# Dense matmuls of a two-layer attention kernel: 512 columns in two places of an eight, or 256 columns in four

## The chip, the cores and the metric

The kernel runs on one core of a Trainium2 chip. The metric is the time of one execution in microseconds (us) on the device; shorter is better.

## What is computed

Two attention layers in a row over an image batch x of 8 images, 256 channels and 32 x 32 positions (1024 tokens). The reference, cut to what matters (layer 1 is the same with its own weights and no qkv bias):

```python
xn = group_norm(x, 32 groups) * gamma + beta
qkv = einsum('bchw,oc->bohw', xn, w_qkv) + b_qkv            # 8 heads of 32 channels: q, k, v
m = softmax(einsum('bhcs,bhct->bhst', q * scale, k * scale), axis=-1)
a = einsum('bhst,bhct->bhcs', m, v)
x = x + einsum('bchw,oc->bohw', a, w_proj) + b_proj
```

All of it is in float32.

## The kernel before, in words

**Blocks and slots.** Each of the two layers has 8 images, so there are 16 blocks. The 8 heads of a block are taken in two groups of 4 (g = 0 and 1), and a block with one group of heads is a slot: 32 slots, numbered n, with g = n % 2. A slot has 64 units: 2 halves of 512 query tokens, times 8 tiles of 128 key tokens, times 4 heads. Eight successive units make an "eight" here, and a unit's place in it is u % 8.

**What a unit does.** The softmax needs the maximum of each query's scores, and the scores are computed twice. `scores_for_max` (L421) computes a tile of scores with queries on partitions into one of three PSUM banks ps_m; VectorE reduces it to its maximum (L708). After each eighth tile VectorE also makes a negated maximum of the row (L716), and SyncE's queue writes it by four DMAs into an extra row of the query operand (L300). `scores_t` (L396) computes the transposed tile into one of three banks ps_t, with that row as one more contraction row, so that ScalarE's exponential (L631) gives the shifted weights pt. L421 runs 40 units (AHEAD) ahead of L396. TensorE issues in unit u: `scores_t(u)`, `dense(u)`, `scores_for_max(u)`, then what belongs to that unit alone.

**What stands in single units.** At u % 8 == 3 (PV_AT) TensorE multiplies the weights of the last two key tiles with V, four heads side by side on 32 output columns each: `weighted_values`, L442, two tiles or 16 matmul records in a block. At u = 11 and 43 the sums of the weights (`sums`, L456) stand ahead of that block; POOL adds up most of the weight tiles for them (L876). VectorE divides after the sums (`divide`, L749 to L765). In slots with g = 1, VectorE takes channel statistics of a later block at u = 23, 26, 28 and 33 (L741), and TensorE the group statistics (`group_stats`, L487) at u = 51, behind weighted values; ScalarE copies their result to gm (L656), and `scores_t` of unit 54 waits for gm_done.

**The dense work.** The projections for other slots are spread over the units: `project_qk` (L464, queries and keys of a later slot), `project_v` (L472, V of the next block) and `project_out` (L479, output of the block before). A step is one PSUM bank ps_d of 128 x 512, with a contraction over 256 channels in two parts (kt = 0, 1). `dense_at(u)` says which step and part stand in unit u: DENSE_AT = (6, 9) puts part 0 of step s at unit 8 s + 6 and part 1 at 8 s + 9, which is place 1 of the next eight. In a slot, steps 0 to 3 are output pieces (g = 0) or V pieces (g = 1), steps 4 to 7 queries and keys. Part 0 first waits until the bank of the step before has been read. Queries, keys and output take one matmul of 512 columns in a part; V takes two of 256 columns.

**Who empties the bank.** One unit after part 1 (LATER), ScalarE writes the rounded high part of queries or keys (L650), and one unit later VectorE the rest (L725). V (L733) and output (L775) are read by VectorE one unit after part 1. All of these stand ahead of that unit's own maximum or behind its exponential, in program order.

**Waits between engines.** L421 of unit u waits for the maximum of unit u - 3, or for what a sums bank needs (L404 to L419). L396 of unit u waits for the exponential of unit u - 3 (L384 to L392). `sums` waits for POOL's additions and for the maximum of unit u - 2. The order on each engine is the program's order, written out by these loops; ScalarE, VectorE and POOL run it as a loop of four slots (`run_slots`), TensorE has all slots unrolled (`write_slots`).

In the trace each float32 matmul of a projection, of weighted values or of the sums shows as two records (L479 runs 128 times in the program, and 256 records stand in the trace); the score matmuls have operands of type float32r and show as one.

Of the kernel before, what the change touches and what calls it, by code (L numbers as in the profile page):

```python
# [36 lines left out]
P = 128  # L37
# [24 lines left out]
DENSE_AT = (6, 9)  # L62
# [86 lines left out]
def dense_at(u, later=0):  # L149


    v = u - later - DENSE_AT[0]
    step, part = divmod(v, 2 * HG)
    if part not in (0, DENSE_AT[1] - DENSE_AT[0]):
        return None, None
    return step, int(part > 0)


def attention_layers(nc, x, w_qkv, w_proj, pars, bias_v, bias_proj, ident_in, group_in, out):
    nc.disable_value_cache = True  # L160
    ctx = ExitStack()
    with ctx:
# [217 lines left out]
        def _(pe):  # L380
# [79 lines left out]
            def project_qk(g, parity, r, kt, bank=ps_d):  # L460

                which, hf = r // NH, r % NH
                c = which * C + g * P
                mm = pe.matmul(bank[:, :], wq[:, kt, c:c + P], xn[parity][:, kt, hf * HALF:(hf + 1) * HALF],  # L464
                               start=(kt == 0), stop=(kt == CT - 1))
                if kt == CT - 1:
                    mm.then_inc(qk_ready, 1)

            def project_v(parity, r, t, bank=ps_d):

                for kt in range(CT):
                    mm = pe.matmul(bank[:, t * C:(t + 1) * C], xn[parity][:, kt, (2 * r + t) * P:(2 * r + t + 1) * P],  # L472
                                   wq[:, kt, 2 * C:3 * C], start=(kt == 0), stop=(kt == CT - 1))
                if t == 1:
                    mm.then_inc(v_ready, 1)

            def project_out(piece, kt):
                hf, ct = piece // CT, piece % CT
                mm = pe.matmul(ps_d[:, :], wp[:, kt, ct * P:(ct + 1) * P],  # L479
                               att[:, kt, hf * HALF:(hf + 1) * HALF], start=(kt == 0), stop=(kt == CT - 1))  # L480
                if kt == CT - 1:
# [62 lines left out]
            def slot(s, first=False, has_next=True, has_second=True, has_third=True):  # L544
                prev = None if first else Slot(s.n - 1, s.j - (1 - s.g), (s.phase + 3) % 4)
                for u in range(UNITS):
                    scores_t(s, u, has_third)
                    dense(s, u, first, has_next, has_second)
# [8 lines left out]
                    if u % (PV_TILES * HG) == PV_AT:  # L557
                        for done in range(u // HG - PV_TILES, u // HG):
                            if done >= 0:
                                weighted_values(s, done // NT, done % NT)  # L560
                            elif not first:
                                weighted_values(prev, NH - 1, NT + done)
                    if s.g == 1 and has_third and u == GN_AT:
# [11 lines left out]
            for r in range(4):  # L575
                for kt in range(CT):
                    project_qk(0, 0, r, kt, start_banks[r])
            for r in range(4):

                pe.wait_ge(qkl_done, r + 1)  # L580
                for t in range(2):
                    project_v(0, r, t, start_banks[r])
# [6 lines left out]
            for w in range(AHEAD):  # L589
                scores_for_max(-1, 1, w - AHEAD + UNITS)  # L590
                if w % MAX_GROUP == 0 and w // MAX_GROUP < 4:
# [4 lines left out]
                    for kt in range(CT):  # L596
                        project_qk(1, 0, r, kt)
# [5 lines left out]
            for piece in range(CT, CT * NH):  # L603
# [5 lines left out]
                for kt in range(CT):  # L609
                    project_out(piece, kt)  # L610
# [338 lines left out]
```

## Time and profile before

| What | us |
|---|---|
| median of 3 runs | 2149.19 (2148.03 to 2149.98) |
| the profiled execution | 2149.15 |
| its span, from the first to the last instruction | 2147.4 |
| PE busy | 2092.4 (97%) |
| POOL busy | 1791.0 (83%) |
| DVE busy | 1696.5 (79%) |
| ACT busy | 1238.8 (58%) |
| PEld busy (weight loads, beside PE) | 1160.0 (54%) |

PE is TensorE's matmul, PEld its weight load, DVE is VectorE, ACT ScalarE, SP SyncE. L12 is line 12 of the kernel. A row of a timeline gives the start in us from the span's start, the length, engine, line, operation, the tiles written and read, their shapes and how many instructions in a row it stands for; in brackets the time that the engine sat idle before it and what ended that. Matmuls overlap in the records: the start of the next one tells the pitch better than a record's length. An eight is told by the blocks of L442 or by the L396 behind them.

### The profile page before, as it was taken

To read this page: it belongs to the slowest core of one execution; us is meant where nothing else is said; L and a number is where in the kernel's file an instruction comes from. 1 tells how busy PE (TensorE), PEld (TensorE's weight loads), DVE (VectorE), ACT (ScalarE), POOL (GpSimd) and SP (SyncE) were. 2 spreads that over 40 slices of the span, in tenths; PEclk is the share of its full clock that TensorE was granted. 3 is DMA by queue.
4 is the path that set the end of the run, shared out by engine and by line. 5 is a ranking of instruction groups with operands and counts; after the bars stand their busy time and mean duration, and the time that the engine had idled before them with its cause. 6 is when DMAs were issued, how large, how long until landed. Compare 5 with 4: busy or idle time off the path is not lost.

```text
span 2147.4 us, 37263 instructions
## 1 busy us (share of the span) xinstructions
PE 2092.4 (97%) x10552; PEld 1160.0 (54%) x10552; DVE 1696.5 (79%) x2896; ACT 1238.8 (58%) x2321; POOL 1791.0 (83%) x567
## 2 busy tenths in 40 slices
PE   5999999999999999999999999999999999999998
PEld 3455555555555555555555555555555555556542
DVE  3878888788887888887887888878887788888881
ACT  2355656566565665656565565655656556565654
POOL 2398988888887988978988888978889889889895
PEclk8799999999999999999999999999999999999999
DMA  4333243322334233244322434223343222433211
GB/s 125 60 57 63 61 100 80 92 44 59 84 80 100 62 68 65 65 100 99 85 50 52 98 79 99 55 56 70 80 99 75 70 56 60 99 80 80 54 27 40
DMA packets 208741, 157.04 MB, mean 73 GB/s; under 512 B 166528, under 2 KB 166784, under 8 KB 208512
## 3 DMA queue, kind: packets, MB, share of 16 engines
q1 hardware_dynamic: 208512, 154.48, 32.0%
q8 instruction: 84, 1.38, 0.3%
q14 instruction: 145, 1.19, 0.2%
HBM read 36.39 MB, written 16.78 MB: 25 GB/s over the span
## 4 chain that ended last, share of the span: by engine, by line
PE 90%; POOL 4%; issue 2%; DVE 2%; SPq 1%; ACT 1%; DMA 1%; DVEq 0%; ACTq 0%; POOLq 0%
PE ps_t L396 23%; PE ps_m L421 21%; PE ps_v L442 21%; PE ps_d L464 10%; PE ps_m L456 6%; PE ps_d L479 5%; PE ps_d L472 5%; POOL acc L876 3%; DVE raw_max L708 1%; SPq L290 1%; ACT pt L631 0%; DMA qs<-neg_max 0%; PE ps_m L464 0%; DMA par<-pars_dram 0%; PE ps_t L487 0%
## 5 line engine op out<-in xcount | busy, mean ns | idle before, releaser
L631 ACT ACTIVATE pt<-ps_t 128x512 f32<-128x512 f32 x2048 | 1110.2, 599 | 835.2 <-PE ps_t L396 823.5
L708 DVE TENSOR_REDUCE raw_max<-ps_m 128x1 f32<-128x512 f32 x2048 | 1316.8, 685 | 304.7 <-PE ps_m L421 265.2
L876 POOL TENSOR_TENSOR acc<-acc,pt 128x2048 f32<-128x2048 f32 x317 | 1450.7, 4576 | 32.7 <-POOL gn_c L861 5.5
L421 PE MATMUL ps_m<-ks,qs 96*128 96x512 f32 x2048 | 994.1, 487 | 14.4 <-DVE raw_max L708 13.2
L396 PE MATMUL ps_t<-qs,ks 97*128 97x512 f32 x2048 | 842.9, 413 | 13.1 <-ACT pt L631 11.7
L396 PEld LDWEIGHTS ps_t<-qs,ks 97*128 97x128 f32 x2048 | 389.7, 190 | 379.3 <-ACT pt L631 158.6
L876 POOL TENSOR_TENSOR acc<-pt 128x2048 f32<-128x2048 f32 x64 | 292.7, 4573 | 264.8 <-ACT pt L631 264.8
L421 PEld LDWEIGHTS ps_m<-ks,qs 96*128 96x128 f32 x2048 | 391.8, 191 | 193.2 <-DVE raw_max L708 115.0
L442 PE MATMUL ps_v<-pt,v 128*32 128x512 f32 x4096 | 492.7, 597 | 0.0
L464 PE MATMUL ps_d<-xn,wq 128*128 128x512 f32 x500 | 263.6, 611 | 5.8 <-ACT xn L663 5.8
L442 PEld LDWEIGHTS ps_v<-pt,v 128*32 128x32 f32 x4096 | 119.5, 109 | 250.4 <-issue 171.0
L479 PE MATMUL ps_d<-att,wp 128*128 128x512 f32 x256 | 130.8, 593 | 3.8 <-DVE att L764 2.9
L472 PE MATMUL ps_d<-wq,xn 128*128 128x256 f32 x488 | 125.1, 378 | 0.0
L464 PEld LDWEIGHTS ps_d<-xn,wq 128*128 128x128 f32 x500 | 98.1, 197 | 31.5 <-issue 11.0
L472 PEld LDWEIGHTS ps_d<-wq,xn 128*128 128x128 f32 x488 | 92.3, 189 | 17.5 <-issue 0.5
L753 DVE STREAM_TRANSPOSE turned<-ps_m 128x512 f32<-128x512 f32 x64 | 45.9, 717 | 40.4 <-PE ps_m L456 38.8
L716 DVE TENSOR_REDUCE neg_max<-raw_max 128x4 fp32r<-128x8 f32 x256 | 41.4, 162 | 41.3 <-DVE raw_max L708 40.2
L456 PE MATMUL ps_m<-pt,ones 128*32 128x512 f32 x536 | 71.6, 607 | 0.3 <-DVE raw_max L708 0.2
L456 PE MATMUL ps_m<-acc,ones 128*32 128x512 f32 x512 | 68.6, 595 | 0.0
L725 DVE SCALAR_TENSOR_TENSOR stage_ql<-ps_d,par,stage_qh 128x512 fp32r<-128x512 f32 x63 | 47.3, 751 | 21.0 <-ACT stage_qh L650 15.0
L479 PEld LDWEIGHTS ps_d<-att,wp 128*128 128x128 f32 x256 | 48.6, 191 | 17.5 <-issue 5.2
L775 DVE SCALAR_TENSOR_TENSOR res<-ps_d,bp,res 128x512 f32<-128x512 f32 x64 | 47.5, 743 | 12.2 <-PE ps_d L479 12.2
(49 smaller groups left out, 540.2 us busy)
## 6 DMA issues: line engine op xcount, KB each, us to landing
ks<-stage_kh SPq DMA_DIRECT2D x256, 128.0 KB, 2.4
qs<-stage_qh SPq DMA_DIRECT2D x256, 128.0 KB, 2.4
ks<-stage_kl SPq DMA_DIRECT2D x128, 128.0 KB, 2.4
qs<-stage_ql SPq DMA_DIRECT2D x128, 128.0 KB, 2.5
qs<-neg_max SPq DMA_DIRECT2D x1024, 0.5 KB, 2.0
xn<-x_dram SPq DMA_DIRECT2D x16, 512.0 KB, 4.5
res<-x_dram SPq DMA_DIRECT2D x16, 512.0 KB, 4.5
between<-res SPq DMA_DIRECT2D x32, 256.0 KB, 2.3
```

What stands on the lines that cost most here:

```text
L396: pe.matmul(ps_t[score_bank(s.g, u)][:, :], ks[s.qk][0:KROWS + 1, h, t * P:(t + 1) * P], qs[s.qk][0:KROWS + 1, h, hf * HALF:(hf + 1) * HAL ...
L421: pe.matmul(ps_m[max_bank(u)][:, :], qs[b][0:KROWS, h, c:c + P], ks[b][0:KROWS, h, kf * HALF:(kf + 1) * HALF], start=True, stop=True).then ...
L442: mm = pe.matmul(ps_v[HD * h:HD * (h + 1), :], v[s.v][:, t, c:c + HD], pt[t % 4][:, h, :], start=(t == 0), stop=(t == NT - 1))
L456: mm = pe.matmul(ps_m[bank][HD * h:HD * (h + 1), :], ones[:, :], tile[:, h, :], start=(k == 0), stop=(k == len(tiles) - 1))
L464: mm = pe.matmul(bank[:, :], wq[:, kt, c:c + P], xn[parity][:, kt, hf * HALF:(hf + 1) * HALF], start=(kt == 0), stop=(kt == CT - 1))
L472: mm = pe.matmul(bank[:, t * C:(t + 1) * C], xn[parity][:, kt, (2 * r + t) * P:(2 * r + t + 1) * P], wq[:, kt, 2 * C:3 * C], start=(kt == ...
L479: mm = pe.matmul(ps_d[:, :], wp[:, kt, ct * P:(ct + 1) * P], att[:, kt, hf * HALF:(hf + 1) * HALF], start=(kt == 0), stop=(kt == CT - 1))
L631: act.activation(pt[t % 4][:, h, :], ps_t[score_bank(s.g, u)][:, :], ACT.Exp, scale=SCALE).then_inc(exp_done, 1)
L708: dve.tensor_reduce(raw_max[:, e % 2, t, kf:kf + 1], ps_m[max_bank(u)][:, :], AX.X, ALU.max)\
L725: dve.scalar_tensor_tensor(out=lo[:, cols], in0=bank[:, :], scalar=par[:, parity, 4 + 2 * which + g:5 + 2 * which + g], in1=hi[:, cols].bi ...
L775: dve.scalar_tensor_tensor(out=r, in0=ps_d[:, :], scalar=bp[:, ct:ct + 1], in1=r, op0=ALU.add, op1=ALU.add).then_inc(proj_done, 1)
L876: pool.tensor_tensor(acc[hf][:, :, :], a[:, :, :], pt[t % 4][:, :, :], ALU.add).then_inc(pool_added, 1)
```

## The change

A part of a dense step becomes one matmul of 256 columns. A step has four parts: column halves k = 0, 1, and in each the two contraction parts kt = 0, 1. DENSE_AT = (3, 5, 7, 9): part 0 stands at place 3 of an eight, behind the block of weighted values there (and, at u = 51 with g = 1, ahead of the group statistics); parts 1 and 2 at places 5 and 7; part 3 at place 1 of the next eight, where part 1 stood before. Part 0's waits move with it. The readers of the bank stay one and two units after the last part. V's four matmuls are the same as before, each now in a place of its own. The calls at the start and the tail run all four parts in a row.

```diff
--- before.py
+++ after.py
@@ -59,7 +59,9 @@
 LATER = 1
 PV_AT = 3
 PV_TILES = 2
-DENSE_AT = (6, 9)
+DENSE_AT = (3, 5, 7, 9)
+PARTS = len(DENSE_AT)
+COLS = HALF // NH
 SUMS_AT = 11
 ROWS_AT = 7
 STATS_AT = (23, 26, 28, 33)
@@ -149,11 +151,9 @@
 def dense_at(u, later=0):
 
 
-    v = u - later - DENSE_AT[0]
-    step, part = divmod(v, 2 * HG)
-    if part not in (0, DENSE_AT[1] - DENSE_AT[0]):
-        return None, None
-    return step, int(part > 0)
+    step, v = divmod(u - later - DENSE_AT[0], 2 * HG)
+    at = v + DENSE_AT[0]
+    return (step, DENSE_AT.index(at)) if at in DENSE_AT else (None, None)
 
 
 def attention_layers(nc, x, w_qkv, w_proj, pars, bias_v, bias_proj, ident_in, group_in, out):
@@ -457,28 +457,31 @@
                                        start=(k == 0), stop=(k == len(tiles) - 1))
                 mm.then_inc(sum_ready, 1)
 
-            def project_qk(g, parity, r, kt, bank=ps_d):
+            def project_qk(g, parity, r, part, bank=ps_d):
 
                 which, hf = r // NH, r % NH
-                c = which * C + g * P
-                mm = pe.matmul(bank[:, :], wq[:, kt, c:c + P], xn[parity][:, kt, hf * HALF:(hf + 1) * HALF],
+                k, kt = part // CT, part % CT
+                c, tok = which * C + g * P, hf * HALF + k * COLS
+                mm = pe.matmul(bank[:, k * COLS:(k + 1) * COLS], wq[:, kt, c:c + P], xn[parity][:, kt, tok:tok + COLS],
                                start=(kt == 0), stop=(kt == CT - 1))
-                if kt == CT - 1:
+                if part == PARTS - 1:
                     mm.then_inc(qk_ready, 1)
 
-            def project_v(parity, r, t, bank=ps_d):
-
-                for kt in range(CT):
-                    mm = pe.matmul(bank[:, t * C:(t + 1) * C], xn[parity][:, kt, (2 * r + t) * P:(2 * r + t + 1) * P],
-                                   wq[:, kt, 2 * C:3 * C], start=(kt == 0), stop=(kt == CT - 1))
-                if t == 1:
+            def project_v(parity, r, part, bank=ps_d):
+
+                t, kt = part // CT, part % CT
+                mm = pe.matmul(bank[:, t * C:(t + 1) * C], xn[parity][:, kt, (2 * r + t) * P:(2 * r + t + 1) * P],
+                               wq[:, kt, 2 * C:3 * C], start=(kt == 0), stop=(kt == CT - 1))
+                if part == PARTS - 1:
                     mm.then_inc(v_ready, 1)
 
-            def project_out(piece, kt):
+            def project_out(piece, part):
                 hf, ct = piece // CT, piece % CT
-                mm = pe.matmul(ps_d[:, :], wp[:, kt, ct * P:(ct + 1) * P],
-                               att[:, kt, hf * HALF:(hf + 1) * HALF], start=(kt == 0), stop=(kt == CT - 1))
-                if kt == CT - 1:
+                k, kt = part // CT, part % CT
+                tok = hf * HALF + k * COLS
+                mm = pe.matmul(ps_d[:, k * COLS:(k + 1) * COLS], wp[:, kt, ct * P:(ct + 1) * P],
+                               att[:, kt, tok:tok + COLS], start=(kt == 0), stop=(kt == CT - 1))
+                if part == PARTS - 1:
                     mm.then_inc(proj_ready, 1)
 
             def group_stats(j, bank):
@@ -545,7 +548,8 @@
                 prev = None if first else Slot(s.n - 1, s.j - (1 - s.g), (s.phase + 3) % 4)
                 for u in range(UNITS):
                     scores_t(s, u, has_third)
-                    dense(s, u, first, has_next, has_second)
+                    if u % (PV_TILES * HG) != PV_AT:
+                        dense(s, u, first, has_next, has_second)
                     if has_next or AHEAD + u < UNITS:
                         scores_for_max(s.n, s.qk, u)
 
@@ -560,6 +564,7 @@
                                 weighted_values(s, done // NT, done % NT)
                             elif not first:
                                 weighted_values(prev, NH - 1, NT + done)
+                        dense(s, u, first, has_next, has_second)
                     if s.g == 1 and has_third and u == GN_AT:
 
                         pe.wait_ge(exp_done, UNITS * s.n + u - 1)
@@ -573,13 +578,13 @@
             pe.wait_ge(wproj_loaded, 16)
             pe.wait_ge(xn_done, CT * NH)
             for r in range(4):
-                for kt in range(CT):
-                    project_qk(0, 0, r, kt, start_banks[r])
+                for part in range(PARTS):
+                    project_qk(0, 0, r, part, start_banks[r])
             for r in range(4):
 
                 pe.wait_ge(qkl_done, r + 1)
-                for t in range(2):
-                    project_v(0, r, t, start_banks[r])
+                for part in range(PARTS):
+                    project_v(0, r, part, start_banks[r])
             pe.wait_ge(gm_done, 1)
             group_stats(1, ps_v)
 
@@ -593,8 +598,8 @@
                     if r:
 
                         pe.wait_ge(qkl_done, 4 + r)
-                    for kt in range(CT):
-                        project_qk(1, 0, r, kt)
+                    for part in range(PARTS):
+                        project_qk(1, 0, r, part)
             write_slots(slot)
             last = plain(SLOTS - 1)
             for done in range(NT - PV_TILES, NT):
@@ -606,8 +611,8 @@
                 if piece == CT:
 
                     pe.wait_ge(norm_done, NH * SLOTS)
-                for kt in range(CT):
-                    project_out(piece, kt)
+                for part in range(PARTS):
+                    project_out(piece, part)
 
 
         @block.scalar
...
@@ -675,9 +680,9 @@
                     step, part = dense_at(u, LATER)
-                    if part == 1 and step < 0 and has_next and not first:
+                    if part == PARTS - 1 and step < 0 and has_next and not first:
...
```

The same replacement of `part == 1` by `part == PARTS - 1` stands in the other places where ScalarE and VectorE read the bank.

## Rows read from the trace of the kernel before

**Rows 1.** The page, part 1: busy time, share, instructions by engine.
```profile
PE 2092.4 (97%) x10552; PEld 1160.0 (54%) x10552; DVE 1696.5 (79%) x2896; ACT 1238.8 (58%) x2321; POOL 1791.0 (83%) x567
```

**Rows 2.** The page, part 4: the chain that ended last, shares by engine.
```profile
PE 90%; POOL 4%; issue 2%; DVE 2%; SPq 1%; ACT 1%; DMA 1%; DVEq 0%; ACTq 0%; POOLq 0%
```

**Rows 3.** PE timeline, 902.3 to 911 us: start, length, line, tiles, count.
```profile
902.40 0.50 PE L396 MATMUL ps_t<-qs,ks 97*128 97x512 f32 x1
...
903.67 1.02 PE L464 MATMUL ps_d<-xn,wq 128*128 128x512 f32 x2
...
904.76 0.40 PE L396 MATMUL ps_t<-qs,ks 97*128 97x512 f32 x1
...
907.50 0.40 PE L396 MATMUL ps_t<-qs,ks 97*128 97x512 f32 x1
907.74 0.39 PE L421 MATMUL ps_m<-ks,qs 96*128 96x512 f32 x1
908.06 1.92 PE L442 MATMUL ps_v<-pt,v 128*32 128x512 f32 x16
909.92 0.50 PE L396 MATMUL ps_t<-qs,ks 97*128 97x512 f32 x1
```

**Rows 4.** PEld timeline, 902.3 to 911 us; brackets: idle before, releaser.
```profile
902.40 0.19 PEld L396 LDWEIGHTS ps_t<-qs,ks 97*128 97x128 f32 x1 [0.84 <-ACT pt L631]
902.51 0.19 PEld L421 LDWEIGHTS ps_m<-ks,qs 96*128 96x128 f32 x1
...
907.50 0.19 PEld L421 LDWEIGHTS ps_m<-ks,qs 96*128 96x128 f32 x1
908.06 0.16 PEld L442 LDWEIGHTS ps_v<-pt,v 128*32 128x32 f32 x8 [0.36 <-ACT pt L631]
```

**Rows 5.** DVE timeline, 902.3 to 911 us.
```profile
903.17 1.29 DVE L708 TENSOR_REDUCE raw_max<-ps_m 128x1 f32<-128x512 f32 x2 [0.66 <-PE ps_m L421]
904.96 1.29 DVE L708 TENSOR_REDUCE raw_max<-ps_m 128x1 f32<-128x512 f32 x2 [0.50 <-PE ps_m L421]
906.41 0.16 DVE L716 TENSOR_REDUCE neg_max<-raw_max 128x4 fp32r<-128x8 f32 x1 [0.16 <-DVE raw_max L708]
906.67 1.89 DVE L708 TENSOR_REDUCE raw_max<-ps_m 128x1 f32<-128x512 f32 x3
908.68 0.75 DVE L725 SCALAR_TENSOR_TENSOR stage_kl<-ps_d,par,stage_kh 128x512 fp32r<-128x512 f32 x1
```

**Rows 6.** PE timeline, 1053 to 1060.3 us: sums, then V projection.
```profile
1053.93 0.39 PE L421 MATMUL ps_m<-ks,qs 96*128 96x512 f32 x1
1054.32 1.06 PE L456 MATMUL ps_m<-pt,ones 128*32 128x512 f32 x8
...
1059.17 1.03 PE L472 MATMUL ps_d<-wq,xn 128*128 128x256 f32 x4
...
1060.27 0.40 PE L396 MATMUL ps_t<-qs,ks 97*128 97x512 f32 x1
```

**Rows 7.** DVE timeline, 1053 to 1060.3 us: maxima before the sums.
```profile
1052.88 1.29 DVE L708 TENSOR_REDUCE raw_max<-ps_m 128x1 f32<-128x512 f32 x2
```

**Rows 8.** PEld timeline, 1067.9 to 1071.5 us: eight with channel statistics.
```profile
1070.30 0.19 PEld L396 LDWEIGHTS ps_t<-qs,ks 97*128 97x128 f32 x1
1070.94 0.19 PEld L421 LDWEIGHTS ps_m<-ks,qs 96*128 96x128 f32 x1 [0.45 <-DVE raw_max L708]
1071.36 0.16 PEld L442 LDWEIGHTS ps_v<-pt,v 128*32 128x32 f32 x8 [0.24 <-ACT pt L631]
```

**Rows 9.** DVE timeline, 1004.5 to 1007.6 us: late negated maximum.
```profile
1005.91 0.16 DVE L716 TENSOR_REDUCE neg_max<-raw_max 128x4 fp32r<-128x8 f32 x1 [0.54 <-DVE raw_max L708]
```

**Rows 10.** DVE timeline, 913 to 918.4 us: the loop turns.
```profile
917.13 1.89 DVE L708 TENSOR_REDUCE raw_max<-ps_m 128x1 f32<-128x512 f32 x3 [3.03 <-issue]
```

**Rows 11.** PEld timeline, 1095.3 to 1099.4 us: group statistics.
```profile
1097.55 0.30 PEld L487 LDWEIGHTS ps_t<-channel_mv,group 128*128 128x128 f32 x2 [0.84 <-ACT pt L631]
...
1099.03 0.19 PEld L396 LDWEIGHTS ps_t<-qs,ks 97*128 97x128 f32 x1 [0.49 <-ACT gm L656]
```

More of the change, by code:

```diff
@@ L677, in slot @@
                     step, part = dense_at(u, LATER)
-                    if part == 1 and step < 0 and has_next and not first:
+                    if part == PARTS - 1 and step < 0 and has_next and not first:
                         qk_high(s.n + 1, 1 - s.g, s.v if s.g == 0 else 1 - s.v, 3)
-                    if part == 1 and step >= 4 and has_second:
+                    if part == PARTS - 1 and step >= 4 and has_second:
                         qk_high(s.n + 2, s.g, 1 - s.v, step - 4)
@@ L780, in slot @@
                     step, part = dense_at(u, LATER)
-                    if part == 1 and 0 <= step < 4:
+                    if part == PARTS - 1 and 0 <= step < 4:
                         if s.g == 0 and not first:
@@ L785, in slot @@
                             v_out(s.j + 1, 1 - s.v, step)
-                    if part == 1 and not has_next and LAST_OUT <= step < LAST_OUT + CT:
+                    if part == PARTS - 1 and not has_next and LAST_OUT <= step < LAST_OUT + CT:
                         project_out(s.j, step - LAST_OUT)
                     step, part = dense_at(u, 2 * LATER)
-                    if part == 1 and step < 0 and has_next and not first:
+                    if part == PARTS - 1 and step < 0 and has_next and not first:
                         qk_low(s.n + 1, 1 - s.g, s.v if s.g == 0 else 1 - s.v, 3)
-                    if part == 1 and step >= 4 and has_second:
+                    if part == PARTS - 1 and step >= 4 and has_second:
                         qk_low(s.n + 2, s.g, 1 - s.v, step - 4)
```

## The prediction, made before the changed kernel had run

> **What bounds the kernel now.** I read the page's busy shares first, then the chain that ended last, then timelines of single eights. An eight is the stretch of eight units between two blocks of weighted values. TensorE is busy 97% of the span [rows 1] and 90% of the last chain runs through it [rows 2]: time lost on TensorE is lost in full, and an engine beside it matters only where it makes TensorE wait. The reader is to see in the plain eight of [rows 3] that nothing waits: score matmuls follow at a pitch of 0.235 us (907.50 to 907.74, and 0.47 for a unit's two), a dense matmul's two records take 1.09 less one score, 0.855 us (903.67 to 904.76), the block of weighted values takes 1.86 (908.06 to 909.92), and from one block's end to the next it is 7.52 (902.40 to 909.92). VectorE idles 0.66 us and 0.50 us in the same eight [rows 5], so it has capacity to spare.
>
> But how near it is to being late is what decides. L421 of unit u waits for the maximum of unit u-3 (three banks). For unit 3, just before weighted values, that is unit 0's maximum, and before unit 0's stands the negated maximum L716, which costs VectorE a gap. In [rows 5] unit 6's maximum starts at 904.96, unit 7's 0.605 later at 905.57 (back to back: 1.29 for two of 0.685), L716 0.84 after that, unit 0's at 906.67, which is 1.10 after unit 7's, and it ends at 907.36. With 0.05 us for the semaphore (unit 0's maximum of another eight ended at 1070.88, the load came at 1070.94 [rows 8]) L421's weights could load at 907.41, and they did load at 907.50, when the score before them began [rows 4]. Spare: 0.09 us. There is a further cover: a late load starts its matmul 0.11 us later (902.40 to 902.51 [rows 4]) where the pitch gives 0.235, so 0.125 us of lateness costs nothing. [rows 8] show it: wanted at 1070.54 (1070.30 plus a pitch), the load came at 1070.94, 0.40 late, and weighted values followed 0.82 after the wanted time instead of 0.56 (907.50 to 908.06 [rows 4]): 0.26 lost of 0.40.
>
> **The change part by part.** *Splitting.* Query/key and output projections become four matmuls of 256 columns, as V's already are. V's four records of 256 in a row cost 1.10 (1059.17 to 1060.27 [rows 6]) less a score, 0.865 us, against 0.855 for the two of 512: weight loads hide behind 256 columns too. I take 0.435 for one piece (half of 0.865, rounded up). At 0.01 per dense matmul, two of which stand in an eight, and 240 eights with dense work (29 slots of eight, four in slot 0, four in slot 30): +3 us at most 5, at least 0.
>
> *The piece behind weighted values.* It adds no gap of its own: the score that follows the block now pays the exposed weight load (0.84 us of idle loader [rows 4]); afterwards the piece pays it and the score's load hides behind the piece. L487, another full-width matmul directly behind such a block, has the same 0.84 [rows 11]. So 0, with a gain bounded below under the rivals. The wait of part 0 moves with it: it now waits behind the block for the eviction of the step before, with all scores queued behind. In [rows 5] that eviction (L725, 908.68 plus 0.75) ends at 909.43, before the block's end at 909.92: 0.49 to spare, 0.1 less after the change. Cost 0, at most as in the fourth rival.
>
> *Moving dense work from units 6 and 1 to 3, 5, 7 and 1.* This is the large term. Before, unit 6's dense matmul stood ahead of L421 of unit 6, and between there and unit 3 came unit 1's whole matmul. Now a piece stands directly ahead of L421 of unit 7, so unit 7's maximum starts only when TensorE delivers it, and only one half-size piece lies between there and unit 3. Count from the start T of unit 7's L421. VectorE: its maximum starts at T+0.43 (904.96 [rows 5] against 904.53, a pitch before 904.76 [rows 3]), unit 0's 1.10 later, it ends 0.69 later, semaphore 0.05: T+2.27 to 2.28. TensorE wants the load after seven pitches and a piece, 7 x 0.235 + 0.435: T+2.08. Late by 0.20 instead of 0.09 early; less the cover of 0.125, a stall of 0.075 us in every eight. VectorE does not catch it up, because it starts each eight idle and its chain hangs on unit 7. Bounds: 0 if the cover is a little larger, 0.20 if there is none; I take 0.075, since [rows 8] measured the cover. There are 180 eights without sums: +13.5.
>
> *Eights with sums* (60). The sums wait for unit 1's maximum. It starts at T+2.14, ends at T+2.82, and the first sum follows such an end by 0.15 (1052.88 plus 1.29 is 1054.17, then 1054.32 [rows 6, 7]): T+2.97. By TensorE's own path: L421 of unit 3 at T+2.08+0.235+0.075, sums 0.39 later [rows 6]: T+2.78. So 0.19 on top of 0.075: 60 x 0.265 = +15.9. Bounds 0.1 and 0.35.
>
> *Eights in which VectorE is late already.* There the whole shift of 0.29 arrives, not 0.075: 0.215 more in 14 eights with channel statistics (like [rows 8]), in seven where L716 starts 0.54 after the maximum instead of 0.16 (like [rows 9]), and in the six where the loop turns [rows 10]: 27 x 0.215 = +5.8. In the eight behind the statistics, the one at unit 28 pushes units 5, 6 and 7 to 1.21, 1.81 and 2.42 after unit 4's maximum, where TensorE would bring unit 7 at 2.28: 0.13 more, 14 times, +1.8.
>
> *A gain.* With group statistics, L396 of unit 54 waits for gm: its load idles 0.49 [rows 11], against 0.045 between loads at the usual pitch (0.235 less 0.19), so 0.445 late, 0.32 after the cover. The piece now at unit 53 fills that: 14 x 0.32 = -4.5.
>
> POOL, the DMA queues and ScalarE get the same work at the same units; the evictions stay one and two units after unit 1's piece. SP's waits on them move with the eight, nothing is put ahead of them. Start and tail run the same columns in halves, inside the first term.
>
> Sum: 3 + 13.5 + 15.9 + 5.8 + 1.8 - 4.5 = +35.5. The profiled execution took 2149.15 us around a span of 2147.4, and the median of the runs is 2149.19, so the two are one number: 2149.2 + 35.5 = **2184.7, taken as 2185 us** (1.7%).
>
> **Rivals.** *VectorE is never late.* If unit 7's maximum came 0.1 earlier than I reckon and the cover were 0.2, all stalls go and only +3 and -4.5 stay: 2148 us. For it: VectorE is busy only 79% [rows 1] and idles a good microsecond per eight. Against: the chain from unit 7 to unit 3 has no idle time in it, and both of its lengths are read, not guessed. 0.08.
>
> *Faster: the weight load hides behind the last pass of weighted values.* The piece's weights could load while the block's last pass still runs, so that the exposed load at the block's end goes. Its price: from the exposed load at 902.40 to the next load at 902.51 [rows 4] is 0.11; and the block's 1.86 is 0.15 over four passes of 0.4275 (half of 0.855). Together up to 0.26, say 0.22, in 240 eights: -53, so 2185 - 53 = 2132 us, faster than before. It decides from 0.15 us per eight on. For it: the piece is plain, its wait long satisfied. Against: both kinds of full-width load behind this block, L396 and L487, show 0.84 idle [rows 4, 11]. 0.10. The Trainium skill, TensorE: Matmul & The Clock Gate, Part 2, says that the queue pulls weight loads ahead of matmuls in flight where row groups don't conflict or the background weight buffer is the target. By that rule the load would lie under the last pass, and the sum would come out near this rival's; the 0.84 us of these rows speak against its holding at this border.
>
> *Gaps too long for VectorE only at the sums.* If the cover takes the 0.075 wholly, 60 sums, the late eights and the split remain: about 2149 + 60 x 0.19 + 7 = 2167 us. This is the forecast with its largest unknown at its lower bound, within its range.
>
> *The eviction ends after the block.* Part 0 then stands still with every score behind it. It decides once L725 comes 0.4 us later than now, by ScalarE's L650 slipping behind another activation. Each 0.3 us beyond would cost 150 eights (five steps of eight) 45 us: 2230. Against: the eviction's inputs come from unit 1's piece, which stays where it was. 0.07.
>
> **How the numbers follow.** The forecast, with its lower form, has 0.75; no lateness 0.08; the hidden load 0.10; the eviction 0.07. A difference of 0.2% (4.3 us) is about what a measurement of this kernel tells from none. The forecast's bounds: stall 0 and sums 0.1 give about 2160, stall 0.12 and sums 0.35 about 2200; widened for the eviction's lighter forms the range is 2157 to 2210, and leaves out both faster rivals and the eviction's full price. Slower: 0.75 + 0.07 = 0.82; same 0.08; faster 0.10.
>
> **What would show it.** Right: in the weight loads, L421 idle with VectorE's maximum as releaser grows at unit 3 of nearly every eight, the matmul record there 0.50 long; blocks of weighted values 7.6 us apart instead of 7.52, and about 0.28 further where sums stand; the 0.84 idle sits before a dense load, none before the score behind it; the wait on gm gone; 256-column records only, at 0.216 each. Wrong: the block-to-block time unchanged in plain eights, an idle under 0.4 before the dense load, or the loader waiting there on VectorE's L725.

## The result, and the profile after

| | median of 4 runs, us | lowest to highest |
|---|---|---|
| before | 2149.15 | 2148.03 to 2149.98 |
| after | 2196.1 | 2194.54 to 2198.29 |

The ratio is 1.022 (95% interval 1.0202 to 1.0237): 47 us slower. The profiled execution of after took 2198.29 us around a span of 2194.9, against 2147.4 before, so 47.5 us of span are to be found. All lines from L396 to L456 keep their numbers; the maximum is now L713 (was L708), the negated maximum L721 (L716), the low-part eviction L730 (L725), query/key projections L465 (L464), V L473, the exponential L636.

The page, parts 1 and 4, of after:

```profile
PE 2124.7 (97%) x11320; PEld 1310.9 (60%) x11320; DVE 1712.0 (78%) x2896; ACT 1247.9 (57%) x2321; POOL 1790.7 (82%) x567
...
PE 84%; DVE 7%; POOL 3%; issue 3%; DVEq 1%; SPq 1%; ACT 1%; DMA 0%; POOLq 0%; ACTq 0%
```

PE, VectorE, ScalarE and POOL are busy for the same shares as in [rows 1], within a point, and the loader, with 768 loads more, for 60% instead of 54%: the loss can't be seen there. The chain shows it: VectorE's share rose from 2% [rows 2] to 7%, though VectorE has the same instructions to run. It is now what TensorE waits for at the end of an eight. Here is the plain eight of after that answers to [rows 3 to 5]. First its weight loads, 920.4 to 928.7 us:

```profile
920.52 0.30 PEld L465 LDWEIGHTS ps_d<-xn,wq 128*128 128x128 f32 x2 [0.84 <-DVE stage_ql L730]
920.85 0.19 PEld L396 LDWEIGHTS ps_t<-qs,ks 97*128 97x128 f32 x1
...
925.43 0.19 PEld L396 LDWEIGHTS ps_t<-qs,ks 97*128 97x128 f32 x1
925.86 0.19 PEld L421 LDWEIGHTS ps_m<-ks,qs 96*128 96x128 f32 x1 [0.25 <-DVE raw_max L713]
926.29 0.16 PEld L442 LDWEIGHTS ps_v<-pt,v 128*32 128x32 f32 x8 [0.24 <-ACT pt L636]
...
928.15 0.30 PEld L465 LDWEIGHTS ps_d<-xn,wq 128*128 128x128 f32 x2 [0.84 <-DVE stage_kl L730]
```

Its PE timeline:

```profile
920.53 0.70 PE L465 MATMUL ps_d<-xn,wq 128*128 128x256 f32 x2
...
925.66 0.39 PE L396 MATMUL ps_t<-qs,ks 97*128 97x512 f32 x1
925.89 0.48 PE L421 MATMUL ps_m<-ks,qs 96*128 96x512 f32 x1
926.30 1.92 PE L442 MATMUL ps_v<-pt,v 128*32 128x512 f32 x16
928.15 0.70 PE L465 MATMUL ps_d<-xn,wq 128*128 128x256 f32 x2
```

And its VectorE:

```profile
922.64 2.07 DVE L713 TENSOR_REDUCE raw_max<-ps_m 128x1 f32<-128x512 f32 x3 [0.21 <-PE ps_m L421]
924.86 0.16 DVE L721 TENSOR_REDUCE neg_max<-raw_max 128x4 fp32r<-128x8 f32 x1 [0.16 <-DVE raw_max L713]
925.12 1.89 DVE L713 TENSOR_REDUCE raw_max<-ps_m 128x1 f32<-128x512 f32 x3
926.92 0.74 DVE L730 SCALAR_TENSOR_TENSOR stage_kl<-ps_d,par,stage_kh 128x512 fp32r<-128x512 f32 x1
```

The load of unit 3's L421 was wanted at 925.66, when the score before it began; unit 0's maximum ended at 925.12 + 0.685 = 925.81, and the load came at 925.86. It is 0.20 late. In [rows 3, 4], without lateness, the block of weighted values began 0.56 behind the score before it; here it begins 0.64 behind 925.66, so 0.08 of the 0.20 is lost. From block to block it is 7.62 us, where it was 7.52.

The waits view needs care here. The loader's waits for the maximum, before and after (us in total, times, longest):

```profile
PEld ps_m L421 <- DVE raw_max L708: 115.0, 382, 3.3
```

```profile
PEld ps_m L421 <- DVE raw_max L713: 102.0, 278, 3.3
```

The sum of these waits *fell*, and the kernel lost time. Counted by place, the idle gaps of over 0.1 us ahead of an L421 load stood at places 1 and 6 before (193 and 184 of the 256 loads at each place), nearly all of them behind the loads of a dense matmul of 512 columns that was still streaming: nothing waited for them. After, 235 of the 256 at place 3 have such a gap (37 before), and there the matmul itself comes late.

In an eight with sums, of the 53 that are not behind a turn of the loop, the PE timeline of after, against [rows 6]:

```profile
945.88 0.48 PE L421 MATMUL ps_m<-ks,qs 96*128 96x512 f32 x1
946.56 1.07 PE L456 MATMUL ps_m<-pt,ones 128*32 128x512 f32 x8 [0.19 <-DVE raw_max L713]
```

The two maxima before it, on VectorE:

```profile
945.12 1.29 DVE L713 TENSOR_REDUCE raw_max<-ps_m 128x1 f32<-128x512 f32 x2
```

They end at 946.41, and the sums follow by 0.15, as in [rows 6, 7]; from L421 to the sums it is 0.68 instead of 0.39.

What was not foreseen stands behind the six turns of the loop. The PE timeline of after at one of them, and the windows view of the same time (stretch, its length, busy time of PE, PEld, DVE, ACT and POOL, granted clock, DMA share, GB/s):

```profile
933.04 0.40 PE L421 MATMUL ps_m<-ks,qs 96*128 96x512 f32 x1
934.78 0.50 PE L396 MATMUL ps_t<-qs,ks 97*128 97x512 f32 x1 [1.34 <-ACT pt L636]
936.57 0.61 PE L421 MATMUL ps_m<-ks,qs 96*128 96x512 f32 x1 [1.28 <-DVE raw_max L713]
937.11 3.44 PE L442 MATMUL ps_v<-pt,v 128*32 128x512 f32 x16
940.48 0.70 PE L473 MATMUL ps_d<-wq,xn 128*128 128x256 f32 x2
```

```profile
933.00:937.00 4.00, 1.38 (x4) 0.37 (x2) 1.18 (x2) 2.64 (x5) 2.06 (x1) 0.98 0.10 7
937.30:940.30 3.00, 3.00 (x16) 0.41 (x10) 1.66 (x3) 0.00 (x0) 0.00 (x0) 0.51 0.20 44
```

The loop's turn holds TensorE for two gaps, as before; then the granted clock is 0.51, its lower level (1.2 of 2.4 GHz), and the block of weighted values takes 3.37 us (937.11 to 940.48) instead of 1.85. After has such a stretch behind each of the six turns; the profile of before has none between 100 and 2050 us.

Every eight of both traces, from the first L442 of one block to that of the next, by kind:

| kind of eight | count | before, us each (median) | after | all of them, after less before |
|---|---|---|---|---|
| plain | 122 | 7.52 | 7.62 | +11.6 |
| with sums | 53 | 9.28 | 9.59 | +15.6 |
| channel statistics | 14 | 7.80 | 8.10 | +4.3 |
| behind the statistics | 14 | 7.52 | 7.73 | +2.2 |
| group statistics | 14 | 8.07 | 7.82 | -3.5 |
| late negated maximum | 7 | 7.69 | 7.96 | +2.0 |
| the loop turns | 6 | 10.24 | 10.66 | +2.4 |
| behind the turn (with sums) | 6 | 9.30 | 11.19 | +11.4 |
| start and tail | | | | +1.5 |

The sum is 47.5.

### The profile page after: what moved, and what is told of

Its sections match the earlier page's. It is cut to its first block, busy times and chain, and to the rows that moved or that the text cites. A ratio compares the mean times of both kernels' runs of the same rounds, so it can differ in the third digit from the quotient of the medians.

```text
span 2194.9 us, 38799 instructions
## 1 busy us (share of the span) xinstructions
PE 2124.7 (97%) x11320; PEld 1310.9 (60%) x11320; DVE 1712.0 (78%) x2896; ACT 1247.9 (57%) x2321; POOL 1790.7 (82%) x567
## 4 chain that ended last, share of the span: by engine, by line
PE 84%; DVE 7%; POOL 3%; issue 3%; DVEq 1%; SPq 1%; ACT 1%; DMA 0%; POOLq 0%; ACTq 0%
PE ps_v L442 21%; PE ps_m L421 19%; PE ps_t L396 18%; PE ps_d L465 10%; DVE raw_max L713 6%; PE ps_m L456 6%; PE ps_d L482 5%; PE ps_d L473 5%; POOL acc L881 3%; SPq L290 1%; ACT pt L636 0%; DVE neg_max L721 0%; PE ps_m L465 0%; DVEq L720 0%; DVEq L709 0%
## 5 line engine op out<-in xcount | busy, mean ns | idle before, releaser
L636 ACT ACTIVATE pt<-ps_t 128x512 f32<-128x512 f32 x2048 | 1121.7, 599 | 873.6 <-PE ps_t L396 869.2
L713 DVE TENSOR_REDUCE raw_max<-ps_m 128x1 f32<-128x512 f32 x2048 | 1337.3, 686 | 341.2 <-PE ps_m L421 285.1
L881 POOL TENSOR_TENSOR acc<-acc,pt 128x2048 f32<-128x2048 f32 x317 | 1450.6, 4576 | 47.5 <-ACT pt L636 18.5
L421 PE MATMUL ps_m<-ks,qs 96*128 96x512 f32 x2048 | 980.1, 480 | 20.9 <-DVE raw_max L713 19.9
L396 PE MATMUL ps_t<-qs,ks 97*128 97x512 f32 x2048 | 859.9, 421 | 11.1 <-ACT pt L636 10.8
L442 PE MATMUL ps_v<-pt,v 128*32 128x512 f32 x4096 | 504.2, 609 | 0.0
L421 PEld LDWEIGHTS ps_m<-ks,qs 96*128 96x128 f32 x2048 | 390.7, 191 | 166.0 <-DVE raw_max L713 102.0
L396 PEld LDWEIGHTS ps_t<-qs,ks 97*128 97x128 f32 x2048 | 390.4, 191 | 104.9 <-ACT pt L636 24.4
L465 PE MATMUL ps_d<-xn,wq 128*128 128x256 f32 x1000 | 316.7, 401 | 5.7 <-ACT xn L668 5.7
L465 PEld LDWEIGHTS ps_d<-xn,wq 128*128 128x128 f32 x1000 | 186.2, 196 | 141.0 <-issue 44.4
L442 PEld LDWEIGHTS ps_v<-pt,v 128*32 128x32 f32 x4096 | 121.2, 111 | 239.3 <-issue 174.1
L482 PE MATMUL ps_d<-att,wp 128*128 128x256 f32 x512 | 158.1, 391 | 4.2 <-DVE att L769 3.3
L473 PE MATMUL ps_d<-wq,xn 128*128 128x256 f32 x488 | 151.1, 391 | 0.0
L482 PEld LDWEIGHTS ps_d<-att,wp 128*128 128x128 f32 x512 | 92.1, 190 | 73.4 <-issue 43.7
L473 PEld LDWEIGHTS ps_d<-wq,xn 128*128 128x128 f32 x488 | 87.9, 190 | 71.0 <-issue 46.9
L456 PE MATMUL ps_m<-pt,ones 128*32 128x512 f32 x536 | 71.6, 607 | 10.9 <-DVE raw_max L713 10.9
L721 DVE TENSOR_REDUCE neg_max<-raw_max 128x4 fp32r<-128x8 f32 x256 | 41.3, 161 | 41.1 <-DVE raw_max L713 40.0
L456 PE MATMUL ps_m<-acc,ones 128*32 128x512 f32 x512 | 69.1, 599 | 0.0
L730 DVE SCALAR_TENSOR_TENSOR stage_ql<-ps_d,par,stage_qh 128x512 fp32r<-128x512 f32 x63 | 46.9, 744 | 14.9 <-ACT stage_qh L655 14.5
```

The costliest lines, as they stand in the source:

```text
L396: pe.matmul(ps_t[score_bank(s.g, u)][:, :], ks[s.qk][0:KROWS + 1, h, t * P:(t + 1) * P], qs[s.qk][0:KROWS + 1, h, hf * HALF:(hf + 1) * HAL ...
L421: pe.matmul(ps_m[max_bank(u)][:, :], qs[b][0:KROWS, h, c:c + P], ks[b][0:KROWS, h, kf * HALF:(kf + 1) * HALF], start=True, stop=True).then ...
L442: mm = pe.matmul(ps_v[HD * h:HD * (h + 1), :], v[s.v][:, t, c:c + HD], pt[t % 4][:, h, :], start=(t == 0), stop=(t == NT - 1))
L456: mm = pe.matmul(ps_m[bank][HD * h:HD * (h + 1), :], ones[:, :], tile[:, h, :], start=(k == 0), stop=(k == len(tiles) - 1))
L465: mm = pe.matmul(bank[:, k * COLS:(k + 1) * COLS], wq[:, kt, c:c + P], xn[parity][:, kt, tok:tok + COLS], start=(kt == 0), stop=(kt == CT ...
L482: mm = pe.matmul(ps_d[:, k * COLS:(k + 1) * COLS], wp[:, kt, ct * P:(ct + 1) * P], att[:, kt, tok:tok + COLS], start=(kt == 0), stop=(kt = ...
```

## The experiments

Theory A: the loss is VectorE's maxima, which come late at unit 3 because of where the pieces stand; it rests on the gap around the negated maximum. Theory B: the split itself costs. Theory C: the piece behind weighted values costs (its wait or its weights). What the turns add, with the lower clock, had to be told apart from all three. Each group of runs had runs of before beside it on the same chip: a median of 2144.96 us for the first four, 2146.87 for the next four, 2149.18 for the last three. A lower clock is counted between 100 and 2050 us of the profiled execution.

**The split alone**, in the old places: both parts of the first half at place 6, both of the second at place 1.

```diff
-DENSE_AT = (3, 5, 7, 9)
+DENSE_AT = (6, 6, 9, 9)
...
-                step, part = dense_at(u)
-                if step is None:
-                    return
+                step, last_part = dense_at(u)
+                if step is not None:
+                    for part in range(PARTS):
+                        if DENSE_AT[part] == DENSE_AT[last_part]:
+                            dense_part(s, step, part, first, has_next, has_second)
```

> Split in four parts of 256 columns, but all in the old places: parts 0 and 1 in unit 6, parts 2 and 3 in unit 1 of the next eight; nothing behind weighted values, nothing in unit 7. Theory (VectorE's maximum of unit 0 comes too late for L421 of unit 3, because a piece stands ahead of L421 of unit 7 and only half a matmul in unit 1): 2149 to 2154 us, plain eights 7.52 to 7.55, sums eights 9.28 to 9.31, no stretch at the lower clock at the loop's turns. Rival (the split itself costs: more records, weight loads in the open): about 2190 us, plain eights 7.6.

Measured: 2161.75 us (2157.63 to 2163.52), ratio 1.0058 (1.0035 to 1.0081), above what was expected. The eights are as expected: plain 7.53, sums 9.29; all eights but those at and behind a turn are 1.8 us longer than in the profile of before, taken together, so as a cause of the stalls B falls. Most of the rest of the excess stands where the clock is low, which had not been expected: a fall behind five of the six turns, which makes the eights there 9.5 us longer (65.28 against 55.78), and a stretch over the last 12.3 us of the kernel, whose tail is 4.1 us longer. The first two turns of this one execution show what the fall doesn't depend on. PE timeline, first turn:

```profile
391.15 0.40 PE L421 MATMUL ps_m<-ks,qs 96*128 96x512 f32 x1
392.57 0.49 PE L396 MATMUL ps_t<-qs,ks 97*128 97x512 f32 x1 [1.02 <-ACT pt L641]
394.39 0.50 PE L421 MATMUL ps_m<-ks,qs 96*128 96x512 f32 x1 [1.33 <-DVE raw_max L718]
394.82 1.92 PE L442 MATMUL ps_v<-pt,v 128*32 128x512 f32 x16
...
651.00 0.40 PE L421 MATMUL ps_m<-ks,qs 96*128 96x512 f32 x1
652.41 0.50 PE L396 MATMUL ps_t<-qs,ks 97*128 97x512 f32 x1 [1.00 <-ACT pt L641]
654.05 0.50 PE L421 MATMUL ps_m<-ks,qs 96*128 96x512 f32 x1 [1.14 <-DVE raw_max L718]
654.48 2.74 PE L442 MATMUL ps_v<-pt,v 128*32 128x512 f32 x16
```

The windows behind the two:

```profile
394.80:398.00 3.20, 3.20 (x23) 1.51 (x23) 2.54 (x5) 0.79 (x2) 0.00 (x0) 1.00 0.19 41
...
654.50:658.00 3.50, 3.50 (x19) 1.15 (x19) 1.94 (x4) 0.02 (x1) 0.00 (x0) 0.64 0.26 57
```

From the start of L421 to that of L396, and from there to the next L421, it is 1.42 and 1.82 us at the first turn, with the clock whole behind it, and 1.41 and 1.64 at the second, with a fall.

**The negated maximum one unit later**, behind the next row's first maximum; the places of after stay.

```diff
-                if w % MAX_GROUP == MAX_GROUP - 1:
+                if w % MAX_GROUP == 0 and not (isinstance(n, int) and n == 0 and e == 0):
+                    negate(*((n, e - 1) if e else (n - 1, NT - 1)))
+                if isinstance(n, int) and n == SLOTS - 1 and w == UNITS - 1:
+                    negate(n, e)
```

> The changed kernel, with VectorE's negated maximum of a row issued one unit later, behind the next row's first maximum instead of ahead of it. Theory: the chain from unit 7's to unit 0's maximum falls from 1.10 us to 0.60, unit 0's is 0.3 us early instead of 0.2 late, the stalls at unit 3 go: plain eights 7.53 to 7.55, sums eights 9.28 to 9.35, 2140 to 2150 us, or up to 11 more if the lower clock at the six turns stays. Rival (the piece behind weighted values, or the split, is what costs): 2185 to 2200 us, as the negated maximum has no part in it.

Measured: 2147.77 us (2144.51 to 2152.77), ratio 1.0004 (0.9988 to 1.0019). VectorE, then the weight loads, of this kernel:

```profile
900.80 2.66 DVE L713 TENSOR_REDUCE raw_max<-ps_m 128x1 f32<-128x512 f32 x4 [0.21 <-PE ps_m L421]
903.38 0.15 DVE L725 TENSOR_REDUCE neg_max<-raw_max 128x4 fp32r<-128x8 f32 x1
903.55 1.29 DVE L713 TENSOR_REDUCE raw_max<-ps_m 128x1 f32<-128x512 f32 x2
```

```profile
903.59 0.19 PEld L396 LDWEIGHTS ps_t<-qs,ks 97*128 97x128 f32 x1
903.83 0.19 PEld L421 LDWEIGHTS ps_m<-ks,qs 96*128 96x128 f32 x1
904.38 0.16 PEld L442 LDWEIGHTS ps_v<-pt,v 128*32 128x32 f32 x8 [0.36 <-ACT pt L636]
```

Units 5 to 7 and unit 0 now run back to back (x4), no idle stands ahead of L421, and 0.36 is again ahead of weighted values as in [rows 4]. Plain eights are 7.53, sums 9.28, channel statistics 7.71. All pieces stand where they stand in after, and the stalls are gone: A holds, B and C fall. Six falls of the clock are still in this profile (9.9 us), behind shorter turns (9.70 against 10.66). That the time is before's all the same comes from the turns and from the eights with statistics or a late negated maximum, which are shorter here than before the change (channel statistics 7.71 against 7.80; group statistics 7.75 against 8.07, most of which after has too).

**Part 2 at place 0 instead of 7**, so that unit 7's maximum isn't held up by a piece.

```diff
-DENSE_AT = (3, 5, 7, 9)
+DENSE_AT = (3, 5, 8, 9)
```

> The changed kernel with the piece of unit 7 moved to unit 0 of the next eight (places 3, 5, 0, 1); the piece behind weighted values stays. Theory: two pieces now lie between L421 of unit 7 and L421 of unit 3, so the load is wanted at T + 2.51 against T + 2.28: no stall. Plain eights 7.52 to 7.55, sums eights about 9.3, 2144 to 2154 us, up to 11 more if the lower clock at the six turns stays. Rival (the long gap without scores, weighted values plus a piece, starves VectorE): 2185 to 2200 us.

Measured: 2170.22 us (2167.58 to 2173.71), ratio 1.0108 (1.0075 to 1.0141): half of the loss is gone, where nearly all of it was expected to go. Plain eights are 7.53 as expected, but sums 9.42 and channel statistics 7.96. VectorE and the weight loads:

```profile
910.96 1.89 DVE L713 TENSOR_REDUCE raw_max<-ps_m 128x1 f32<-128x512 f32 x3 [0.21 <-PE ps_m L421]
913.00 0.16 DVE L721 TENSOR_REDUCE neg_max<-raw_max 128x4 fp32r<-128x8 f32 x1 [0.16 <-DVE raw_max L713]
913.26 1.89 DVE L713 TENSOR_REDUCE raw_max<-ps_m 128x1 f32<-128x512 f32 x3
```

```profile
913.73 0.19 PEld L396 LDWEIGHTS ps_t<-qs,ks 97*128 97x128 f32 x1
914.01 0.19 PEld L421 LDWEIGHTS ps_m<-ks,qs 96*128 96x128 f32 x1
```

My reckoning took unit 7's maximum as waiting for TensorE. But the piece at place 5 delays unit 5, whose maximum and the next two then run back to back (x3), so unit 7's is VectorE's own and unit 0's ends at 913.94. That makes L421 0.04 late, which the cover of 0.125 takes, and by the same count the sums 0.11 late (the eights with sums are 0.14 longer than before). Five falls of the clock (1.2 to 1.6 us each) are in it too.

**Nothing behind weighted values**: part 0 at place 5, part 1 at place 6.

```diff
-DENSE_AT = (3, 5, 7, 9)
+DENSE_AT = (5, 6, 7, 9)
```

> The changed kernel with the piece behind weighted values moved to unit 6 (places 5, 6, 7, 1). Theory: unit 7's piece and the half matmul in unit 1 stand as in the changed kernel, so unit 0's maximum is 0.20 late again: plain eights 7.60 to 7.64, sums eights 9.55 to 9.62, 2180 to 2198 us, depending on the lower clock at the turns. Rival (the piece behind weighted values is what costs): 2146 to 2156 us, plain eights 7.53.

Measured: 2193.8 us (2190.94 to 2196.25), ratio 1.0219 (1.0185 to 1.0252). Plain 7.63, sums 9.59: after's times. The score behind the block pays for its weights again:

```profile
419.79 0.19 PEld L396 LDWEIGHTS ps_t<-qs,ks 97*128 97x128 f32 x1 [0.84 <-issue]
```

So C falls by itself, and one idle of 0.84 per block stays, whichever load stands there.

**No loop on ScalarE, VectorE and POOL.** One run kept the loop with a single pass over 28 slots (the first diff); the next wrote all slots out (the second); a third wrote out before in the same way.

```diff
-    with eng.Fori(0, LOOPS) as i:
-        for k in range(LOOP_SLOTS):
-            slot(looped(i, k))
+    n = LOOPS * LOOP_SLOTS
+    with eng.Fori(0, 1) as i:
+        for k in range(n):
+            slot(Slot(n * i + LOOP_FROM + k, n // 2 * i + (LOOP_FROM + k) // 2, (LOOP_FROM + k) % 4))
```

```diff
 def run_slots(eng, slot):
-    slot(plain(0), first=True)
-    with eng.Fori(0, LOOPS) as i:
-        for k in range(LOOP_SLOTS):
-            slot(looped(i, k))
...
+    write_slots(slot)
```

> The changed kernel, with ScalarE's, VectorE's and POOL's loop of four slots written as one pass of 28 slots: same instructions and register waits, but the loop never turns. Theory (each of six turns costs TensorE about 3.0 us of standing still, and after it a stretch of 3.4 us at the lower clock costs 1.9 more): no lower clock between 150 and 2050 us, eights at the former turns 7.62 and 9.6, all others as in the changed kernel, 2196 - 6 x 4.9 = 2167 us (2162 to 2172). Rival (fetching instructions costs as much spread out): above 2180 us.

> The changed kernel, with all slots of ScalarE, VectorE and POOL written out, so that their waits compare with constants. In the slots that are written out already (29 to 31), VectorE's unit-0 maximum starts 0.80 us after unit 7's instead of 1.10. Theory: by that 0.30 the load at unit 3 is 0.1 us early instead of 0.20 late; plain eights 7.53 to 7.56, sums eights 9.27 to 9.32, no turns, 2122 to 2136 us. Rival (the change costs TensorE time of its own, by the piece behind weighted values or the smaller matmuls): plain eights stay at 7.62 and the time at 2160 to 2170, as with one pass.

> The kernel before, with all slots of ScalarE, VectorE and POOL written out. Theory: only its turns go (6 x 2.7 = 16 us) and part of the stalls at the channel statistics: plain eights 7.52, 2124 to 2134 us, so that the change makes within 6 us of no difference when both are written out. Rival: the changed kernel, written out, stays 20 us or more above this one.

Measured: 2130.21 us (2128.2 to 2131.65; ratio 0.9923, 0.9906 to 0.994), 2132.17 (2126.8 to 2132.73; 0.9924, 0.9904 to 0.9945) and 2127.8 (2123.45 to 2128.04; 0.9905, 0.9886 to 0.9923). The one-pass run missed: it was to keep the long chain around the negated maximum and lose the turns, but of the register instructions that ScalarE, VectorE and POOL run in after (3024 of them on VectorE) none is left in its trace, so it is the written-out kernel over again and told nothing apart. The written-out kernel of after, VectorE:

```profile
896.68 2.06 DVE L708 TENSOR_REDUCE raw_max<-ps_m 128x1 f32<-128x512 f32 x3 [0.21 <-PE ps_m L416]
898.77 0.16 DVE L716 TENSOR_REDUCE neg_max<-raw_max 128x4 fp32r<-128x8 f32 x1
898.85 1.89 DVE L708 TENSOR_REDUCE raw_max<-ps_m 128x1 f32<-128x512 f32 x3
```

From the negated maximum's start to the next maximum's it is 0.08 us, where after has 0.26 (924.86 to 925.12), and no idle stands ahead of it. Unit 7's maximum is the last 0.69 of the first row and starts at 898.05; from there to unit 0's it is 0.80 instead of 1.10. That is 0.30 taken from a lateness of 0.20: plain eights are 7.54, sums 9.29. The turns are gone too (7.54, and 9.30 behind), with no fall of the clock. Without the loop the change costs 4.4 us by the medians (2132.17 against 2127.8), and the two intervals overlap; by the eights of the two profiles it is 3.0 us.

**Before once more**, for the turns alone.

> The kernel before once more, for another trace of it. If the lower clock after a turn belongs to the change, none stands between 150 and 2050 us here either, and eights behind a turn take 9.3. If it depends on where the standing still falls in time, some may show here: eights behind a turn near 10.9, and a time of 2150 to 2157 us; without any 2143 to 2149.

Measured: 2148.02 us, turns of 10.32 to 10.52, the eights behind them 9.29 to 9.30, no fall at any. With [rows 10]'s trace that is twelve turns without one.

**Two passes of twelve slots**, the rest written out, to do what the one-pass run didn't.

```diff
+    turns, length = 2, 12
+    with eng.Fori(0, turns) as i:
+        for k in range(length):
+            slot(Slot(length * i + LOOP_FROM + k, length // 2 * i + (LOOP_FROM + k) // 2, (LOOP_FROM + k) % 4))
```

> The changed kernel, with ScalarE's, VectorE's and POOL's loop as two passes of 12 slots (slots 1 to 24, register waits), and slots 25 to 31 written out. Theory: the loop turns once, behind slot 12; the other five places where it turned take 7.62 and 9.6 and have no lower clock, while plain eights of slots 1 to 24 stay at 7.62 and sums eights at 9.59, since the register waits stay; 2160 to 2170 us. Rival (the stalls at unit 3 came with the turns): plain eights 7.54 here too, about 2135 us.

Measured: 2168.25 us (2163.82 to 2168.61), ratio 1.0079 (1.0055 to 1.0102). Plain eights 7.62 and sums 9.60 stay as in after, while five of the six old turns are ordinary eights of 7.63 or 7.64, with 9.30 to 9.61 behind them; the one that is left takes 10.83, and 12.31 behind it at the lower clock. The stalls in every eight and the turns are two things, and both need the looped code.

**Written out, with the negated maximum later**, for after and for before.

```diff
+    write_slots(slot)
...
+                if w % MAX_GROUP == 0 and not (isinstance(n, int) and n == 0 and e == 0):
+                    negate(*((n, e - 1) if e else (n - 1, NT - 1)))
```

> The changed kernel written out, and its negated maximum one unit later. Theory: the 14 eights with channel statistics, 7.91 written out, fall to 7.55 to 7.75; the rest as written out; 2122 to 2130 us, below both kernels. Rival: the later negated maximum only moves the wait to the sums, 2130 us or more.

> The kernel before written out, and its negated maximum one unit later. Theory: the eights with channel statistics go from 7.60 to 7.52, nothing else changes; 2122 to 2129 us, the same as the changed kernel with both within 5 us. Rival: the places of the pieces still matter by more than 5 us.

Measured: 2125.98 us (2122.85 to 2129.16; ratio 0.9886, 0.9859 to 0.9912) and 2126.58 (2123.57 to 2131.85; 0.9898, 0.987 to 0.9926). Both beat both kernels, by about 1.1% and 1.0% against before, and where the pieces stand no longer tells: plain eights are 7.53 and 7.52, sums 9.28 and 9.27.

## Why the prediction was right

Slower, as forecast, by the mechanism forecast; 2185 was 11 us short, and most of the missing part had no term. By its own steps, in us for one eight:

| step of the prediction | forecast | measured |
|---|---|---|
| plain: stall 0.075 and split 0.0125 | 0.09 | 0.095 |
| sums: 0.265 and split | 0.28 | 0.295 |
| channel statistics: 0.075 + 0.215 and split | 0.30 | 0.31 |
| late negated maximum: the same | 0.30 | 0.28 |
| the loop turns: the same | 0.30 | 0.40 |
| behind the statistics: 0.075 + 0.13 and split | 0.22 | 0.16 |
| group statistics: 0.09 less 0.32 | -0.23 | -0.25 |
| behind the turn: 0.28, as every eight with sums | 0.28 | 1.90 |

(The split's +3 over 240 eights is 0.0125; measured are the differences of the table of the result, over their counts.)

*The stall.* "Late by 0.20, less the cover of 0.125" was read from the new eight to the hundredth: wanted 925.66, come 925.86, 0.08 to 0.10 lost. That the negated maximum's gap is the cause is shown from two sides: with it moved out of the chain, or with the chain shortened by writing the loop out, the stall is gone with all pieces where the change puts them. That the places matter is shown by the split in the old places, which has no stall.

*The split.* +3 forecast, +1.8 measured alone. The prediction's own price, 0.01 for each of two dense matmuls in 240 eights, comes to 4.8, its upper bound; 3 was taken without a sum of its own.

*The piece behind weighted values.* Costed at 0: right, by the run that has none there. The rows show 0.84 of idle ahead of the dense load with VectorE's L730 as releaser, and the prediction had named "the loader waiting there on VectorE's L725" as a sign against it. The label is only the wait that came last: L730 ended at 926.92 + 0.74 = 927.66, 0.49 before the load. The idle is the same 0.84 with any releaser ([rows 4]: the exponential; here and in the run with the score there: L730 and issue). The load stays in the open whatever was waited for.

*The group statistics.* The wait on gm, 14 times in [rows 11]'s view, has no line in after; with the stall in the same eights it comes to -3.5 over 14 of them, where -3.3 was forecast.

*The rivals.* VectorE never late, and gaps only at the sums: refuted at 925.86, in a plain eight. The eviction: 0.49 to spare at the block's end, where 0.39 was reckoned. The hidden weight load: 0.84 idle in after ahead of nearly every dense load behind a block. The Trainium skill (TensorE: Matmul & The Clock Gate, Part 2, step by step) says that weight loads are pulled ahead of matmuls in flight where row groups don't conflict or the load goes to the background weight buffer; at this border the rows show no such thing, for L396, L465 and the group statistics' load [rows 11] alike, and whether its conditions hold here no run shows.

*What was missing* is a term: in "six where the loop turns" only VectorE's shift was counted, with TensorE's clock taken as it was in the trace of before. Behind the six turns the eights with sums are 11.4 us longer, of which 6 x 0.3 is the stall of any eight with sums and some 9.6 the lower clock. Without them the median of after, 2196.1, would be near 2186, if its other runs had them as the profiled one had. Start and tail, 1.5 us, had no term either. Whether the change brings the falls about is open (below).

## What to carry to other kernels

Before work is moved on the engine that bounds, follow the chain of the engine beside it from one point where it starts idle to the next place where it is waited for, with every gap between dependent instructions in it, and compare that with the time the moved work leaves: 0.29 us less room made most eights 0.1 to 0.3 us longer with TensorE busy 97% before and after, and what shortens that chain (written-out code for looped code, a small reduction issued one step later) made the order of the pieces indifferent. A total of waits by pair of engines says little of the loss: here it fell from 115 to 102 us while the waits moved to where TensorE had nothing left to stream.

## What the runs showed of the hardware

**The clock behind short gaps.** A turn shows as two gaps in TensorE's matmuls: from one start to the next it is 1.4 to 1.9 us, then 0.9 to 2.1 us, in all these traces. They were followed by a stretch at half the clock in 6 of 6 turns of after, 6 of 6 with nothing behind weighted values, 6 of 6 with the negated maximum later (where the second is but 0.9 to 1.25), 5 of 6 in two others, at the one turn of the two passes, and in 0 of 12 in the two profiles of before. A fall behind a turn of after costs 1.6 us (11.19 against 9.59); where the low clock lasts longer it costs more (12.31 against 9.60 with two passes). The gaps' lengths alone don't decide it (1.42 + 1.82 without, 1.41 + 1.64 with, in one execution). The Trainium skill, TensorE: Matmul & The Clock Gate, Part 1, says that the clock gate judges activity in windows that run freely and don't start with the kernel; that the same gaps come out both ways agrees with it, but no run here shifted a turn in time to show it. The turns of one execution go mostly together, so the profiles are few cases, and it stays open whether the split makes a fall likelier.

The times of before beside the first four runs, with the mean clock of each, lie at 2142.98 to 2145.07 us for 0.993 to 0.994 and at 2152.13 to 2156.74 for 0.987 to 0.989 (two of sixteen stand between), some 9 us apart. Six falls would make that much, but none of the longer ones has a trace here. Before written out with the negated maximum later, which has no turns, spreads nearly as far (2123.57 us at 0.993, 2131.85 at 0.987), so the difference needs no falls behind turns.

**Registers in a dependent chain.** In looped VectorE code it is 1.10 us from one maximum to the next with a negated maximum between them; written out, with the same reductions, it is 0.80. Register instructions stand between them in the looped trace and none in the written-out one. That they take the 0.30 is read from this; no run took them away and kept the loop.

**A loop of one pass** leaves no registers on these engines: it is as fast as written-out code (2130.21 against 2132.17 us).
